# Self-attention of a transformer block: score matmuls of two heads in the two 64-row halves of the array, head-group loads three groups ahead, result kept feature-major

## The diff under test

- q and k of a group lie in one buffer of 128 partitions x (q, k) x two pairs x 1024 tokens. Heads f = 0 and f = 1 of a pair lie in partitions 0 to 63 and 64 to 127: three products of 16 rows (the product of the two low parts is left out), 48 rows, and the two rows of the maximum. Each matmul of the scores reads 48 or 50 rows of one half; the two halves are issued one after the other into different PSUM banks.
- A slot for the maxima holds 512 keys of both heads of a pair. One reduction gives two maxima, negated, and a small minimum joins the two key halves.
- Rows and v have four buffers each. A load is 12 DMAs of rows and one of v, before 16 and one, and is issued three groups ahead.
- The maxima of a unit go out in four DMAs, before in one.
- ScalarE instead of VectorE takes the output out of PSUM. It is neither transposed nor divided: it is stored feature-major with its sums in five DMAs, before one. The sums of a whole batch are inverted later, and cross_q multiplies the loaded output by the broadcast inverses on GpSimd, without the transposes that it had there. In cross_q two additions move from VectorE to ScalarE and two subtractions from GpSimd to VectorE.
- The step loop runs over batches of eight units, the first and the last written out.

```diff
     def __init__(self, m):
-        self.rows = [m.sb(f"rows{i}", [P, CPB, HG, CH], F32R) for i in range(4)]
-        self.v = [m.sb(f"v{i}", [P, KT, HG, VW]) for i in range(2)]
+        self.rows = [m.sb(f"rows{i}", [P, 2, PAIRS, T], F32R) for i in range(NBUF)]
+        self.v = [m.sb(f"v{i}", [P, KT, HG, VW]) for i in range(NBUF)]
...
-    def load_self(self, sp, s, n, par):
+    def load_self(self, sp, s, n, buf):
 
         for which in range(2):
-            stack_rows(sp, s["qk"][which], n, which, self.rows[2 * which + par], self.self_in[par])
-        sp.dma_start(self.v[par][:, :, :, :].rearrange("p t h e -> p t (h e)"), s["v"][n])\
-            .then_inc(self.self_in[par], 16)
+            for half in range(2):
+                for block in range(BLOCKS):
+                    lo = (0, 0, 1)[block] if which == 0 else (0, 1, 0)[block]
+                    src = s["qk"][which, lo].rearrange("n (p f e) c t -> n f e p (c t)", p=PAIRS, f=2)[n, half]
+                    at = half * HALF + block * HD
+                    sp.dma_start(words(self.rows[buf][at:at + HD, which, :, :]), src).then_inc(self.self_in[buf], 16)
+        sp.dma_start(self.v[buf][:, :, :, :].rearrange("p t h e -> p t (h e)"), s["v"][n])\
+            .then_inc(self.self_in[buf], 16)
...
         @block.sync
...
+            def step(b):
+                first, final = isinstance(b, int) and b == 0, isinstance(b, int) and b == B - 1
+                for unit in range(UB):
+                    g, qc = unit_of(unit)
+                    if qc == 0 and there(b, unit + 2 * (NBUF - 1)):
+                        ahead = NG * b + g + NBUF - 1
+                        need(sp, pv_done, KT * (UB * b + unit))
+                        shared.load_self(sp, s, ahead, (g + NBUF - 1) % NBUF)
+                    if there(b, unit - 1):
+                        store(b, unit - 1)
+                    if not first and unit in (1, 2):
+                        shared.load_sums(sp, s, b - 1, unit - 1)
+                    if not first and unit in (3, 4):
+                        shared.store_recip(sp, s, b - 1, unit - 3)
+                    if not first and unit in (5, 6):
+                        sp.wait_ge(shared.recip_stored[unit - 5], 16 * b)
+                    if final and unit >= UB - 2:
                         shared.load_residual(sp, s, chunk_view(a["x"]), 0, 0, qc)
+                    if there(b, unit + 1):
+                        max_rows(b, unit + 1)
...
         @block.tensor
...
+            def score_max(b, unit, j):
+
+                g, qc = unit_of(unit)
+                p, t, c = j // (2 * TPC), j // 2 % TPC, j % 2
+                dst = take("max", b, unit, j)
+                for half in range(2):
+                    at = slice(half * HALF, half * HALF + ROW_MAX)
+                    last = pe.matmul(dst[:, half * CH:(half + 1) * CH], q[g][at, p, qc * CH + t * P:qc * CH + (t + 1) * P],
+                                     kk[g][at, p, c * CH:(c + 1) * CH], start=True, stop=True)
                 last.then_inc(filled, 1)
...
+            def score_exp(b, unit, st, p):
+
+                g, qc = unit_of(unit)
+                for half in range(2):
+                    i = HG * st + 2 * p + half
+                    at = slice(half * HALF, half * HALF + ROWS)
+                    need(pe, exp_done, NEXP * (UB * b + unit) + i + 1 - reuse(i, exp_bank))
+                    pe.matmul(s_exp[exp_bank[i]][:, :], kk[g][at, p, st * P:(st + 1) * P],
+                              q[g][at, p, qc * CH:(qc + 1) * CH], start=True, stop=True).then_inc(s_done, 1)
...
+            def step(b):
+                for unit in range(UB):
+                    g, qc = unit_of(unit)
+                    pe.wait_ge(max_in, MAX_ROWS * (UB * b + unit + 1))
                     for st in range(KT):
+                        score_exp(b, unit, st, 0)
+                        for i in range(2):
+                            ahead, j = Slots.tile(unit, st, i)
+                            if j == 0 and ahead % CPB == 0 and there(b, ahead):
+                                pe.wait_ge(rows_in[ahead // CPB % NBUF], SELF_LOADS * (b + ahead // UB + 1))
+                            if there(b, ahead):
+                                score_max(b, ahead, j)
+                            if i == 0 and st == MAXT_STEP and there(b, unit + 1):
+                                turn_max(b, unit + 1)
+                        score_exp(b, unit, st, 1)
+                        if st > 0:
+                            values(b, unit, st - 1)
+                        elif there(b, unit - 1):
+                            values(b, unit - 1, KT - 1)
...
         @block.vector
...
+            def reduce(b, unit, j):
+                p, t, c = j // (2 * TPC), j // 2 % TPC, j % 2
+                dve.tensor_reduce(maxima[unit % 2][:, c, :, p, t],
+                                  item("max", b, unit, j).rearrange("p (f k) -> p f k", f=2), AX_X, ALU.max, negate=True)\
+                    .then_inc(emptied, 1)
+
+            def join(b, unit):
+                u = UB * b + unit
+                dve.wait_ge(emptied, slots.at("max", b, unit, NMAX - 1)[0] + 1)
+                need(dve, negated, u)
+                dve.tensor_tensor(top[:, :, :, :], maxima[unit % 2][:, 0, :, :, :], maxima[unit % 2][:, 1, :, :, :], ALU.min)\
+                    .then_inc(joined, 1)
...
 class Residual:
...
+    def pool_scale(self, pool, k, par):
+
+        pool.wait_ge(self.loaded[par], RESIDUAL_LOADS[self.row] * (k + 1))
+        for c in range(DC):
+            pool.tensor_tensor(self.attT[par][:, c, :], self.attT[par][:, c, :], self.shared.recip[par][:, c, :], ALU.mult)\
+                .then_inc(self.attT_sb, 1)
```

More of the change, by code:

```diff
@@ L37 @@
 VW = 2 * HD
[L43 to L46, removed]
+HALF = 64
+BLOCKS = 3
+ROW_MAX = BLOCKS * HD
+ROWS = ROW_MAX + 2
+PAIRS = HG // 2
+NBUF = 4
+UB = NG * CPB
 def back(k, par, n):
@@ L78, in steps, with batches, there @@
         step(n // 2, n % 2)
+def batches(eng, step):
+    step(0)
+    with eng.Fori(1, B - 1) as b:
+        step(b)
+    step(B - 1)
+def there(b, unit):
+    return not isinstance(b, int) or 0 <= b * UB + unit < NU
 class Arena:
@@ L270, in _ @@
             pool.wait_ge(ones_sb, 1)
[L271 to L274, removed]
+            for i in range(NBUF):
+                shared.ones_k(pool, pool_rows, 2 * i, i)
+            pool.wait_ge(pool_rows, 2 * NBUF)
             for c in range(DC):
@@ L640, in self_attention @@
         m = Arena(nc, stack, "sa")
[L641 to L647, removed]
+        q, kk = [r[:, 0, :, :] for r in shared.rows], [r[:, 1, :, :] for r in shared.rows]
+        v = shared.v
+        maxima = [m.sb(f"maxima{i}", [P, 2, 2, PAIRS, TPC]) for i in range(2)]
+        top = m.sb("top", [P, 2, PAIRS, TPC])
+        maxrows, maxT = m.sb("maxrows", [P, 2, PAIRS, 2, TPC], F32R), m.sb("maxT", [2 * NMAX, P], F32R)
+        zeros = m.sb("zeros", [P, 2, PAIRS, TPC])
+        o_sb = [m.sb(f"o_sb{i}", [P, CH]) for i in range(2)]
         NP_ = 4
@@ L654, in self_attention @@
         slots = Slots()
[L655 to L658, removed]
+        rows_in, out_done = shared.self_in, shared.out_done
+        zero, max_in, filled, emptied, joined, own, negated, s_done, exp_done, pv_done, o_done, w_in = (
+            m.sem(n) for n in ("zero", "max_in", "filled", "emptied", "joined", "own", "negated", "s_done", "exp_done",
+                               "pv_done", "o_done", "w_in"))
@@ L659, in self_attention, with unit_of, max_rows, store @@
         block = stack.enter_context(nc.Block())
+        def unit_of(unit):
+            return unit // CPB % NG, unit % CPB
         @block.sync
         def _(sp):
[L663 to L668, removed]
+            def max_rows(b, unit):
+                g, qc = unit_of(unit)
+                sp.wait_ge(emptied, slots.at("maxT", b, unit, 0)[0] + 1)
+                for half in range(2):
+                    at = half * HALF + ROW_MAX
+                    for p in range(PAIRS):
+                        row = (half * PAIRS + p) * 2 * TPC
+                        dst = words(q[g][at:at + 2, p, qc * CH:(qc + 1) * CH]).rearrange("r (t x) -> r t x", t=TPC)
+                        sp.dma_start(dst, words(maxT[row:row + 2 * TPC, :])).then_inc(max_in, 16)
+            def store(b, unit):
+                g, qc = unit_of(unit)
+                b = b if unit >= 0 else b - 1
+                sp.wait_ge(o_done, UB * b + unit % UB + 1)
+                for h in range(HG):
+                    dst = s["attT"][b, qc][g * GW + h * HD:g * GW + (h + 1) * HD, :]
+                    sp.dma_start(dst, o_sb[qc][h * VW:h * VW + HD, :]).then_inc(out_done[qc], 16)
+                sp.dma_start(s["sums"][b, qc][g * HG:(g + 1) * HG, :], o_sb[qc][HD:P:VW, :]).then_inc(out_done[qc], 16)
+            max_rows(0, 0)
@@ L688, in store @@
[L688 to L695, removed]
+            for n in range(2, NBUF - 1):
```

(131 more changed lines are left out.)

239 lines of the change are left out of this document (82 added, 157 removed).

## The program it belongs to

```python
t_sa, t_ca, t_mlp = split(silu(t_emb) @ tp_w + tp_b)
h = layernorm(x, ln1_g, ln1_b)
q, k, v = h @ sa_wq + sa_bq, h @ sa_wk + sa_bk, h @ sa_wv + sa_bv    # 16 heads of 16
attn = softmax(q @ k.T / 4)                                          # 1024 x 1024 per head
x = x + (attn @ v) @ sa_wo + sa_bo + t_sa
h = layernorm(x, ln3_g, ln3_b)
x = x + cross_attention(h, context_emb, mask) + t_ca                 # 77 keys
h = layernorm(x, ln2_g, ln2_b)
x = x + gelu(h @ w1 + b1) @ w2 + b2 + t_mlp
```

## The kernel as it stood

| | before |
|---|---|
| time, median of 3 runs | 1672.39 us |
| runs | 1676.91, 1665.91, 1672.39 us |
| span of the profiled execution | 1668.0 us |
| TensorE busy, of the span | 1438.0 us, 86% |
| VectorE busy | 1039.2 us, 62% |
| ScalarE busy | 860.9 us, 52% |
| GpSimd busy | 285.9 us, 17% |
| mean granted TensorE clock | 0.914 |
| DMA, mean over the span | 81 GB/s |

### One profiled run, no edit

The page is one execution under the profiler, slowest core; times in us unless marked ns, Lnnn a source line. Parts: engine busy times, 40 slices in busy tenths (PEclk is TensorE's granted clock), DMA queues, the critical chain, the costliest instruction groups (busy, mean ns, idle before and its releaser), DMA issues. The chain is left out here.

```text
span 1668.0 us, 24190 instructions
## 1 busy us (share of the span) xinstructions
PE 1438.0 (86%) x7510; PEld 881.2 (53%) x7510; DVE 1039.2 (62%) x1399; ACT 860.9 (52%) x1495; POOL 285.9 (17%) x309
## 2 busy tenths in 40 slices
PE   3893898897898898898889889897878998799998
PEld 1562454454454454454444444443646775698987
DVE  5651776775676676686676667562758884655442
ACT  0330174664565565565565556474335886446362
POOL 5452000000000000000000000001555664212120
PEclk8897598998998898998998898899998999799999
DMA  5589515405413523531540550511763444213100
GB/s 135 174 286 259 116 27 67 63 15 64 67 25 49 66 31 43 70 42 28 70 62 12 66 66 13 90 36 45 235 225 87 107 101 108 64 45 89 44 26 26
DMA packets 164788, 135.28 MB, mean 81 GB/s; under 512 B 89469, under 2 KB 127089, under 8 KB 164729
## 3 DMA queue, kind: packets, MB, share of 16 engines
q1 hardware_dynamic: 163329, 131.61, 38.7%
q0 software_dynamic: 544, 2.10, 0.5%
q10 hardware_dynamic: 856, 0.82, 0.1%
HBM read 82.33 MB, written 51.63 MB: 80 GB/s over the span
## 5 line engine op out<-in xcount | busy, mean ns | idle before, releaser
L841 DVE TENSOR_REDUCE sa_maxima<-sa_slot 128x1 f32<-128x1024 f32 x512 | 605.2, 1220 | 308.3 <-PE sa_slot L741 301.9
L827 ACT ACTIVATE sa_probs<-sa_s_exp 128x512 f32<-128x512 f32 x1024 | 558.4, 597 | 448.5 <-PE sa_s_exp L789 433.6
L741 PE MATMUL sa_slot<-shared_rows 96*128 96x512 f32 x1024 | 352.1, 428 | 132.7 <-DMA shared_v<-v_ones 104.8
L789 PE MATMUL sa_s_exp<-shared_rows 98*128 98x512 f32 x1024 | 404.6, 438 | 2.8 <-ACT sa_probs L827 2.2
L741 PEld LDWEIGHTS sa_slot<-shared_rows 96*128 96x128 f32 x1024 | 201.9, 204 | 202.8 <-issue 121.4
L763 PE MATMUL sa_o<-sa_probs,shared_v 128*32 128x512 f32 x2048 | 290.0, 640 | 1.0 <-ACT sa_probs L827 0.9
L789 PEld LDWEIGHTS sa_s_exp<-shared_rows 98*128 98x128 f32 x1024 | 181.7, 198 | 205.9 <-ACT sa_probs L827 156.0
L709 POOL TENSOR_TENSOR sa_minus<-sa_zeros,sa_maxima 128x16 f32<-128x16 f32 x32 | 7.0, 217 | 923.5 <-DVE sa_maxima L841 923.5
L1487 PE MATMUL mlp_w<-shared_rows 128*128 128x256 f32 x768 | 95.6, 287 | 3.5 <-DVE shared_rows L1544 3.5
L1487 PEld LDWEIGHTS mlp_w<-shared_rows 128*128 128x128 f32 x768 | 94.1, 194 | 4.1 <-DVE shared_rows L1544 4.1
L763 PEld LDWEIGHTS sa_o<-sa_probs,shared_v 128*32 128x32 f32 x2048 | 41.2, 110 | 100.8 <-issue 81.4
(11 more groups left out here) (139 smaller groups left out, 1351.6 us busy)
## 6 DMA issues: line engine op xcount, KB each, us to landing
shared_rows<-qk_parts SPq DMA_DIRECT2D x256, 128.0 KB, 8.4
shared_x<-in_x SPq DMA_DIRECT2D x16, 512.0 KB, 4.0
qk_parts<-qkv_hi SPq DMA_DIRECT2D x16, 512.0 KB, 4.4
qk_parts<-qkv_lo SPq DMA_DIRECT2D x16, 512.0 KB, 5.0
v_ones<-qkv_vaug SPq DMA_DIRECT2D x32, 256.0 KB, 4.4
shared_v<-v_ones SPq DMA_DIRECT2D x16, 512.0 KB, 13.4
shared_att<-attn SPq DMA_DIRECT2D x64, 128.0 KB, 3.1
shared_rows<-cross_q_parts SPq DMA_DIRECT2D x32, 256.0 KB
```

The source lines that it names most:

```text
L741: last = pe.matmul(dst[:, c * CH:(c + 1) * CH], tile, kk[par][0:ROWS_SCORE, c, h, :], start=True, stop=True)
L789: pe.matmul(s_exp[exp_bank[i]][:, :], kk[par][0:ROWS, st // TPC, h, st % TPC * P:(st % TPC + 1) * P], q[par][0:ROWS, qc, h, :], start=True ...
L827: act.activation(probs[st % NP_][:, h, :], s_exp[exp_bank[HG * st + h]][:, :], ACT.Exp, scale=SCALE)\
L841: dve.tensor_reduce(maxima[qc][:, j:j + 1], item("max", u, j)[:, :], AX_X, ALU.max).then_inc(emptied, 1)
```

## Forecast, written ahead of the run

TensorE was taken to bound self-attention before, VectorE after. Units of 670 us plus 27 us of first maxima make 697 instead of 950 us: 1672 - 253 = 1419 us, between 1365 and 1505 us.

## Timing with the edit

The edit saved 10.6% of the run time.

| | before | after |
|---|---|---|
| time, median of 4 runs | 1674.16 us | 1497.30 us |
| runs | 1665.91 to 1676.91 us | 1491.62 to 1500.17 us |
| ratio to before, 95% interval | | 0.8944, 0.8911 to 0.8977 |
| span of the profiled execution | 1668.0 us | 1498.3 us |
| TensorE, VectorE, ScalarE busy | 1438.0, 1039.2, 860.9 us | 1284.1, 1006.3, 854.8 us |

The change made the kernel faster by 10.6%, 177 us. The profiled execution of after took 1500.17 us by its own time.

A forecast was written before the change was run, and what follows sets the result against it.

The forecast's parts named there:

- That TensorE bounds the kernel before, and that row halves of the array overlap: Self-attention step of 3.07 us bound by TensorE; overlapping halves cut four score pairs to about 1.1 us, TensorE to 2.15 us.
- The sign that the prediction took for it: Value matmuls of self-attention: 2048 of 640 ns each fill only 290 us, taken to show that array tiles overlap.
- Without the overlap: Case in self-attention: a step stays near 3.0 us, only load waits and output work go; about 1530 us.
- That the wait for loads ends: Self-attention: loads three groups ahead end TensorE's wait of 104.8 us, counted inside the stage's difference.
- That VectorE's two reductions, 2.36 us, bound the new step, at 2.45 us with the hand-overs: Self-attention step: VectorE bounds it with 2.36 us; 2.45 us with hand-overs between two slots, 19.6 us for eight steps.
- That the rest of a unit adds 1.3 us: Self-attention unit: joined maxima, transposed maxima and four small DMAs add about 1.3 us; 21 us a unit, 670 for 32.
- That the stage before lasts 950 us: Self-attention in the kernel before: from about 168 to 1118 us, some 950 us, to be replaced by 697 us.
- the maxima ahead of the first step: Start of self-attention: 22 reductions of 1.18 us for the first unit and a half add 27 us, making 697 us.
- That the clock is the strongest danger: Self-attention at granted 0.50: a step takes 4.3 us, the whole about 1850 us; slower by over 1% given 0.05.
- That cross_q costs nothing: In cross_q work only moves between engines; nothing was counted for it.

## Looking back

### Why the direction was right and the saving a third smaller than summed

The change saved 177 us where 253 were forecast. The main cause of the faster kernel is twofold, and each part was taken away by itself. With the loads issued one group ahead again, and all else of the change kept, the kernel took 1560.4 instead of 1497.3 us: the longer lead is worth 63 us. With every score matmul reading the rows of both halves, so that no two run side by side, it took 1587.2 us: the overlap of the halves is worth 90 us. Each was measured with the other in place, so the two need not add up. The remaining 24 us of the 177 were not isolated. Read from the traces, they are a balance. The shorter load, some 14.5 us instead of 18, goes with 73 us less: with the near loads a unit with a load cost 5.5 us more than one without, in the kernel before 10.7, over 14 units. Against it stand some 40 us of the new order of the work, which without the overlap makes a unit 1.3 us longer than before, and 12 us more in the later stages.

**That TensorE bounds the kernel before, and that row halves of the array overlap: right.** The step went from 3.07 to 2.61 us with the overlap, and back to 3.07 us with the matmuls over all rows at the full clock, where four maxima matmuls took 1.09 instead of 0.64 us. The Trainium skill says in TensorE: Matmul & The Clock Gate, section Part 3: Packing small matmuls, that matmuls in distinct row groups run at the same time; this trace agrees, 0.64 beside 1.09 us. The sign that the prediction took for it, 2048 value matmuls of 640 ns in 290 us, is weaker than it looked: the maxima's score matmuls of the kernel before, 96 rows each and so not in separate halves, also fill less (352.1 us) than their count times their mean (1024 of 428 ns). Without the overlap the prediction expected about 1530 us; it was 1587 us.

**That the wait for loads ends: right, and it was worth more than its 104.8 us.** A unit with a load took 35.7 us before and one without 25.0, 149 us over 14 units, since behind the waits steps ran at the lower granted clock (behind one of them, steps of 5.6 and 4.2 us instead of 3.07, at a mean granted clock of 0.59). After the change, units with and without a load are alike. The sum did not use the 104.8 us, since it replaced the whole stage. Not all of the gain is the lead: with loads one group ahead, a load still cost only 5.5 us a unit. And the early second load, in the same queue, put the first score matmul 12 us later than without it, which the prediction left out.

**That VectorE's two reductions, 2.36 us, bound the new step, at 2.45 us with the hand-overs: wrong; this is the step that failed.** The step is 2.61 us in the loop and 2.67 us in the written-out batches. With each reduction reading half of its keys, VectorE had 1.07 us a step less to do and the step stayed at 2.61 us. It is a chain through the three PSUM banks of the scores. From the start of the value matmuls to that of the first score pair it takes 0.99 us, from there to the first exponential 0.53, the exponential 0.60, the hand-over to the fourth score, which needs that exponential's bank, 0.05, and from there to the next value matmuls, which follow in TensorE's order, 0.43: 2.60 us. With each exponential shortened by 0.2 us as well, the step fell by 0.2 us, to 2.40 us. The trace of the kernel before had shown this chain already, in its last unit, where there are no maxima left and VectorE is idle. Timeline of the kernel before:

```profile
1135.31 1.06 PE L763 MATMUL sa_o<-sa_probs,shared_v 128*32 128x512 f32 x8
1136.31 0.96 PE L789 MATMUL sa_s_exp<-shared_rows 98*128 98x512 f32 x3
1137.49 0.49 PE L789 MATMUL sa_s_exp<-shared_rows 98*128 98x512 f32 x1 [0.22 <-ACT sa_probs L827]
1137.98 1.06 PE L763 MATMUL sa_o<-sa_probs,shared_v 128*32 128x512 f32 x8
...
1145.98 1.06 PE L763 MATMUL sa_o<-sa_probs,shared_v 128*32 128x512 f32 x8 [0.94 <-ACT sa_probs L827]
```

A step without any maxima took 2.67 us there, so cheaper maxima alone could not be expected to bring it much below that. The estimate looked at the busy time of each engine and not at this stretch.

**That the rest of a unit adds 1.3 us: too small.** Beyond eight regular steps a unit has 2.2 us in the loop: 1.1 in the step with the transposed maxima, where TensorE waits for VectorE to free the slot (0.5 us of it went with the halved reductions), 0.6 at the unit's start behind the copy of the output, and 0.5 where the bank order is shifted by one. Together the unit is 23.1 to 23.4 us instead of the 20.9 that were summed, and 1.3 to 1.8 us of the difference come from the regular step. Over 29 units this is 67 us; the first unit, the one at the loop's repeat and the last one (27.4, 27.9 and 28.9 us) add 21 more. Where every score matmul read all rows, the unit took 26.3 us beside 25.0 of the kernel before: the new order of the work by itself is the dearer one, and the overlap pays for it first.

**That the stage before lasts 950 us: read 30 us too short, and by luck this helped.** The prediction took the stage from the first reduction of maxima to the last, at about 1118 us. But the last unit has no maxima: its value matmuls end at 1147.0 us (the last line above), and the first score matmul starts at 166.6 us, 980 us in all. With this the same terms give 1389 instead of 1419 us, and the shortfall would have been 108 us instead of 78; a range moved down with the sum would have ended below the measured time. In the traced executions, where the same sum gives 1415 us, the 83 us up to 1498 are made up of 88 us in the units (758 instead of 670 us), 9 us in the maxima ahead of the first step (36 us from the first score matmul to the first value matmul, before and after alike, where 27 were summed), 4 us of a later first score matmul and 12 us in the later stages, less the 30 us.

**That the clock is the strongest danger: right as a mechanism, in a small place.** In most of self-attention the granted clock stays at 0.99. The first steps ran at 0.50 and took 4.06 us, where the prediction had put 4.3. In the last unit it was 0.50 again; six steps took 25.2 us, beside 16.5 us where the last unit kept the full clock (as with the halved reductions). With both matmuls of a pair in one half it was 0.50 all through self-attention, a step took 5.57 us and the kernel 2204.5 us, slower than before. What keeps the clock up in the changed kernel was not isolated.

**That cross_q costs nothing: slightly wrong.** The stages behind self-attention took 12 us more, and TensorE waited 25.6 us there for the multiplications by the inverses on GpSimd. This was read from the trace and not run by itself.

### What to carry to other kernels

When one engine's work is about to be halved, look in the old trace for a stretch where that work is already missing, such as a last iteration: a forecast well below its step needs a reason (2.67 us here, against 2.45 forecast and 2.61 to 2.67 measured). Follow the ring of buffers as a chain of its own, since engines that each have slack can still bound one another; moving one score matmul of a step behind the value matmuls only passed the wait on here (a step of 2.61 us before and after the move, and a kernel 24 us slower). A longer lead for loads is worth the wait and the slow steps behind each wait, less what the earlier loads take from the first one in the queue.

### What the runs showed of the hardware

The granted clock can stay at 0.50, 1.2 GHz, while TensorE is busy nearly all the time: with all score matmuls in one 64-row half, TensorE was busy for 1174 of 1200 us inside self-attention and the clock was 0.50 throughout, and in the last unit of the changed kernel, with only exponential scores of 50 rows and value matmuls left, it was 0.50 with 26.5 of 29.8 us busy. With 114 rows in the exponential scores the last unit ran at 1.00, as it did with 98 rows before. The Trainium skill says in TensorE: Matmul & The Clock Gate, section What's actually happening, that the gate follows how busy TensorE has recently been; the busy time of the profile alone does not decide it here. Nor do the rows of the matmuls alone: with halved reductions the last unit, also with 50 rows, ran its six steps in 16.5 us at the full clock. One execution of each kernel was traced for this. The mean granted clock of the four executions went from 0.933 to 0.945 in the changed kernel and from 0.934 to 0.948 with halved reductions, so the clock of the last unit may differ between executions of one kernel; what decides it stays open.
